# Row means through one-column products, one row sum moved between engines, and the output product begun with block 1

**Profile.** One profiled execution on the slowest core, in us unless ns is written; L12 is line 12 of the kernel. 1 busy time (PEld: TensorE's weight loads), 2 busy tenths in 40 slices (PEclk: granted clock), 3 DMA queues, 4 the chain that ended last, 5 costly groups with the idle time before them and its releaser, 6 DMA issues.

```text
span 51.6 us, 1034 instructions; the slowest of 8 cores (50.7 to 51.6 us)
## 1 busy us (share of the span) xinstructions
PE 44.8 (87%) x370; PEld 39.0 (76%) x370; DVE 36.8 (71%) x95; ACT 29.2 (57%) x62; POOL 2.7 (5%) x12
## 2 busy tenths in 40 slices
PE   3999895999999999989999999999999999992000
PEld 3665593899999973652999799999999999990000
DVE  0879412559998998979856989928999996027920
ACT  4500202365588999989979997379997930000000
POOL 4800400000000000000000000000000000000400
PEclk9999999999999999999999999999999999999995
DMA  0298989999999899999999997300000000000032
GB/s 0 84 310 183 233 232 286 362 210 244 429 413 398 296 381 308 324 333 238 270 305 260 321 302 273 146 22 0 0 0 0 13 0 0 0 0 0 0 102 101
DMA packets 3317, 9.52 MB, mean 184 GB/s; under 512 B 496, under 2 KB 752, under 8 KB 3184
## 3 DMA queue, kind: packets, MB, share of 16 engines
q1 hardware_dynamic: 3312, 9.46, 59.0%
HBM read 9.19 MB, written 0.26 MB: 183 GB/s over the span
## 4 chain that ended last, share of the span: by engine, by line
issue 81%; DMA 6%; DVE 4%; POOLq 1%; POOL 1%; DVEq 1%
DMA x_sb<-x 6%; DVE stats L451 1%; DVE xc L454 1%; POOLq L53 1%; POOL rstd L275 1%; DVE probs L673 1%; DVEq L53 1%; DVE mv L452 0%; DVE vare L455 0%; POOLq L274 0%
## 5 line engine op out<-in xcount | busy, mean ns | idle before, releaser
L683 PE MATMUL t_bank<-const-bfloat16-1.0 128*128 128x256 bf16 x23 | 5.0, 403 | 0.8 <-PEq L1000 0.8
L472 DVE TENSOR_REDUCE mx<-s_bank 128x4 f32<-128x512 f32 x8 | 5.2, 685 | 0.1
L925 PE MATMUL s_bank<-down_split,qst 128*128 128x256 f32 x24 | 5.2, 284 | 0.0
L546 DVE TENSOR_TENSOR down_split<-down_sb,down_split 128x512 fp32r<-128x512 f32 x8 | 5.2, 684 | 0.0
L925 PE MATMUL t_bank<-down_split,qst 128*128 128x256 f32 x24 | 5.2, 281 | 0.0
L710 PE MATMUL o_bank<-wq_sb,xT 128*128 128x128 f32 x32 | 4.5, 284 | 0.2 <-ACT xT L285 0.2
L683 PEld LDWEIGHTS t_bank<-const-bfloat16-1.0 128*128 128x128 bf16 x23 | 3.1, 139 | 2.0 <-issue 0.7
L305 ACT ACTIVATE probs<-t_bank 128x512 f32<-128x512 f32 x8 | 4.5, 598 | 0.2 <-PE t_bank L763 0.2
L335 ACT ACTIVATE down_split<-down_sb 128x512 fp32r<-128x512 f32 x8 | 4.6, 621 | 0.0
L710 PEld LDWEIGHTS o_bank<-wq_sb,xT 128*128 128x128 f32 x32 | 3.9, 191 | 0.5 <-ACT xT L285 0.5
L925 PEld LDWEIGHTS s_bank<-down_split,qst 128*128 128x128 f32 x24 | 4.2, 188 | 0.0
(11 more groups left out here) (122 smaller groups left out, 96.8 us busy)
## 6 DMA issues: line engine op xcount, KB each, us to landing
up_sb<-up SPq DMA_DIRECT2D x4, 512.0 KB, 14.8
down_sb<-down SPq DMA_DIRECT2D x4, 512.0 KB, 19.9
small_sb<-small SPq DMA_DIRECT2D x1, 1296.0 KB, 12.4
wq_sb<-wq SPq DMA_DIRECT2D x4, 256.0 KB, 7.0
wo_sb<-wo SPq DMA_DIRECT2D x2, 512.0 KB, 9.3
keys_sb<-keys SPq DMA_DIRECT2D x2, 256.0 KB, 5.9
affine_sb<-affine SPq DMA_DIRECT2D x1, 512.0 KB, 20.8
x_sb<-x SPq DMA_DIRECT2D x1, 256.0 KB, 3.1
```

The source lines that it names most:

```text
L472: nc.vector.reduce_max(mx[:, j, 4 * n:4 * n + 4], s_bank[n][:, :].rearrange("p (n k) -> p n k", n=4), AX.X).then_inc(s_done, 1)
L546: nc.vector.tensor_tensor(down_split[:, 1, m], down_sb[:, m], down_split[:, 0, m].bitcast(FP32), ALU.subtract).then_inc(down_low[m], 1)
L683: nc.tensor.matmul(b[:, 0:2 * P], ones[:, 0:P], ones, start=True, stop=True)
L925: last = nc.tensor.matmul(y_bank[n][:, 0:OUT_HALF], h_split(part, slice(m, m + 1))[:, 0, :], down_split[:, w, m, halves[n]], start=(m + pa ...
```

**Timings so far.**

| | before |
|---|---|
| time, median of 2 runs | 52.89 us (52.88 to 52.9) |
| the profiled execution's own time | 53.4 us |
| its span on the slowest core | 51.6 us (cores: 50.7 to 51.6) |
| PE busy | 44.8 us, 87% |
| DVE busy | 36.8 us, 71% |
| ACT busy | 29.2 us, 57% |
| PE busy from 24 to 44 us of the span | 20.00 of 20 us |
| granted TensorE clock there | 1.00 |

**Reference program.**

```python
x = x + tanh(g_xattn) * xattn(layernorm(x), ctx)     # x: 8 x 128 x 512
x = x + tanh(g_ffn) * ffn(layernorm(x))
# xattn: 32 heads of 16, 8 key heads, softmax, then out @ Wo (512 x 512)
# ffn(h): u = relu(h @ up_w)**2 @ down_w             # 512 -> 1024 -> 512
#         lat = (h @ fc1_w) @ expert_w * (sum of the two largest of h @ gate_w)
#         return layernorm(u + lat @ fc2_w) * gamma + beta
```

**Modification.** The sums become one column for each block (`wo_mean` is 128 x 4), and `average_out(j)` multiplies block j's `oT` with that column: four products of one column each, straight to the layout that VectorE adds up. The memset, ScalarE's copy and the transpose go. `sum_wo(0)` on ScalarE moves from ahead of the exponentials of blocks 2 and 3 to behind them; `sum_wo(3)` moves from ScalarE to VectorE, between `take_sums(3)` and `head_outputs(2)`; VectorE now centres block 1 and ScalarE block 0. The output product begins with block 1.

```diff
-        wo_mean = sb("wo_mean", [P, KT, MEAN])
+        wo_mean = sb("wo_mean", [P, KT])
...
             take_max(2)
-            act.wait_ge(pool_const, 4)
-            sum_wo(0)
             take_sums(1)
             exponentials(2, 0)
             exponentials(2, 1)
             exponentials(3, 0)
             exponentials(3, 1)
             take_sums(2)
-            centre(1)
+            sum_wo(0)
+            centre(0)
             centre(2)
-            sum_wo(3)
             take_out(2)
             take_out(3)
...
-            act.wait_ge(mean_parts, 1)
-            nc.scalar.activation(means[:, :], a_bank[1][:, 0:P], ACT.Copy).then_inc(mean_evac, 1)
...
             take_out(1)
-            centre(0)
+            centre(1)
             sum_wo(2)
             take_sums(3)
+            sum_wo(3)
             head_outputs(2)
             head_outputs(3)
             centre(3)
...
-            chained(nc.vector.reduce_sum(mean_off[:, :], a_bank[1][:, P:2 * P:MEAN], AX.X))
+            chained(nc.vector.reduce_sum(mean_off[:, :], a_bank[1][:, 0:KT], AX.X))
...
-                opens, closes = j == 0, j == (3, 2)[n]
+                opens, closes = j == 1, j == (3, 2)[n]
...
+            def average_out(j):
+                pe.wait_ge(maxT_ready[BLOCKS - 1], 1)
+                pe.wait_ge(wo_summed[j], 1)
+                pe.wait_ge(oT_ready[j], 1)
+                last = nc.tensor.matmul(a_bank[1][:, j:j + 1], oT[:, j, :], wo_mean[:, j:j + 1], start=True, stop=True)
+                if j == KT - 1:
+                    last.then_inc(mean_full, 1)
...
             weigh_values(2)
+            average_out(1)
             weigh_values(3)
             transpose_sums(2)
+            add_out(1, 0)
+            transpose_sums(3)
+            add_out(1, 1)
+            transpose_out(2)
             add_out(0, 0)
-            transpose_sums(3)
-            add_out(1, 0)
-            transpose_out(2)
+            transpose_out(3)
             add_out(0, 1)
-            transpose_out(3)
-            add_out(1, 1)
             add_out(2, 0)
             add_out(3, 0)
             add_out(3, 1)
             add_out(2, 1)
-
-            for k in range(KT):
-                rows = slice(k * MEAN, (k + 1) * MEAN)
-                last = nc.tensor.matmul(a_bank[1][rows, 0:P], wo_mean[:, k, :], oT[:, k, :], start=True, stop=True,
-                                        tile_position=(0, k * MEAN))
-            last.then_inc(mean_parts, 1)
+            average_out(0)
+            average_out(2)
+            average_out(3)
...
             last.then_inc(x2_full, 1)
-            pe.wait_ge(mean_evac, 1)
-            nc.tensor.transpose(a_bank[1][:, P:2 * P], means[:, :], ident[:, :]).then_inc(mean_full, 1)
             pe.wait_ge(lat_ready, 1)
```

More of the change, by code:

```diff
@@ L38 @@
 VW = 2 * HD
-MEAN = 32
 GQ = GROUP // 2 * P
@@ L130, in flamingo_block @@
         out_sb = probs[:, 2, 0, :]
-        means = probs[:, 3, 1, 0:P]
         relu = wq_sb[:, 0:2].rearrange("p j k c -> p (j k c)").rearrange("p (m t) -> p m t", m=MT)
@@ L180, in flamingo_block @@
         attended, x2T_ready = sem("attended"), sem("x2T_ready")
-        mean_parts, mean_evac, mean_full, mean_ready = (
-            sem("mean_parts"), sem("mean_evac"), sem("mean_full"), sem("mean_ready"))
+        mean_full, mean_ready = sem("mean_full"), sem("mean_ready")
         x2_full = sem("x2_full")
@@ L271, in _ @@
             nc.gpsimd.memset(v_ones[:, :, :], 1.0).then_inc(pool_const, 1)
-            nc.gpsimd.memset(wo_mean[:, :, :], 0.0).then_inc(pool_const, 1)
-            pool.wait_ge(pool_const, 4)
+            pool.wait_ge(pool_const, 3)
             pool.wait_ge(var_ready, 1)
@@ L316, in centre @@
                 act.wait_ge(wo_summed[j], 1)
-                nc.scalar.activation(wo_sb[:, j], wo_sb[:, j], ACT.Identity, bias=wo_mean[:, j, 0:1],
+                nc.scalar.activation(wo_sb[:, j], wo_sb[:, j], ACT.Identity, bias=wo_mean[:, j:j + 1],
                                      scale=float(D)).then_inc(wo_centred[j], 1)
@@ L347, in sum_wo @@
                 nc.scalar.activation(wo_copy[:, :], wo_sb[:, j], ACT.Copy, scale=-1.0,
-                                     accum_out=wo_mean[:, j, 0:1]).then_inc(wo_summed[j], 1)
+                                     accum_out=wo_mean[:, j:j + 1]).then_inc(wo_summed[j], 1)
             def take_values():
@@ L518, in sum_wo @@
                 dve.wait_ge(wo_in[j // per_wo], 16)
-                nc.vector.tensor_reduce(out=wo_mean[:, j, 0:1], in_=wo_sb[:, j], axis=AX.X, op=ALU.add,
+                nc.vector.tensor_reduce(out=wo_mean[:, j:j + 1], in_=wo_sb[:, j], axis=AX.X, op=ALU.add,
                                         negate=True).then_inc(wo_summed[j], 1)
@@ L523, in centre @@
                 dve.wait_ge(wo_summed[j], 1)
-                nc.vector.tensor_scalar(wo_sb[:, j], wo_sb[:, j], float(D), wo_mean[:, j, 0:1],
+                nc.vector.tensor_scalar(wo_sb[:, j], wo_sb[:, j], float(D), wo_mean[:, j:j + 1],
                                         ALU.mult, ALU.add).then_inc(wo_centred[j], 1)
@@ L592, in _ @@
             take_sums(0)
-            dve.wait_ge(pool_const, 4)
             sum_wo(1)
```

**Effect.** Slower: a run takes 1.0% more time than it did.

| | before | after |
|---|---|---|
| time, median (13 and 14 runs) | 53.16 us | 53.75 us (53.52 to 54.72) |
| ratio, with its 95% interval | | 1.0104 (1.0077 to 1.0131) |
| the profiled execution's own time | 53.4 us | 53.55 us |
| its span on the slowest core | 51.6 us | 51.8 us (cores: 50.9 to 51.8) |
| PE, DVE, ACT busy | 44.8, 36.8, 29.2 us | 44.6, 37.4, 28.5 us |

The change makes the kernel slower by 1.04%, which is 0.55 us of 53.16 (0.41 to 0.70). The kernel before came out 0.27 us above the median of its first two runs.

What follows compares the result with a forecast made beforehand. TensorE's chain, without a pause from 24 to 44 us, was taken as the bound; +0.45 (row sum) - 0.1 (exponentials) - 0.1 (mean) = +0.25 us gave 53.1 us, between 52.65 and 53.5 us.

Steps and rivals of the forecast that it cites:

- The exponentials' lead: ScalarE ahead of block 2's exponentials: one row sum fewer, about 0.1 us sooner, perhaps half eaten by block 3's one-column product.
- The row sum on VectorE: Block 3's 0.68 us sum ahead of head_outputs(2): quotient later, TensorE waits 0.4 to 0.5 us at transpose_out(2); +0.45 us.
- The mean: On TensorE, old products and transpose go; three one-column products behind the output product cost 0.3 to 0.5 us; net -0.1 us.
- The strongest way to the other side: Exponentials' lead carries through VectorE to the quotient, one-column products cost 0.05 us each, wait paid back: ends at 52.6 us.

**Why the prediction was wrong.**

The forecast was 53.1 us, 0.21 us above the 52.89 us known then, within 52.65 to 53.5; measured were 53.75 us, by the ratio 0.55 us above the kernel before. Of the 0.65 us by which it missed, 0.27 us is the level of the kernel before itself, 53.16 us in the longer series; the rest is a loss that was forecast too small. Its frame held: TensorE had no free stretch from 24 to 44 us (20.00 of 20 us busy before), and of the 0.56 us by which `expand` began later, counted from block 0's first exponentials, 0.51 us stood at VectorE's last statistics, close to the end of the kernel.

**The main cause** is two costs in TensorE's chain, each shown by a kernel that has it alone and by one that lacks it. VectorE's row sum, placed ahead of head_outputs(2), makes TensorE wait at transpose_out(2): alone it cost 0.31 us by the trace (ratio 1.0048), and moving it behind the quotients in the changed kernel gave 0.33 us back. The one-column products of the mean cost 0.24 us alone (ratio 1.0046), and putting the old mean back into the changed kernel gave 0.29 us back, 0.07 us of it through the wider buffer that came back with it. With both undone, what was left of the change took the time of the kernel before (ratio 0.9988; 0.11 us less by the trace).

**The exponentials' lead: right.** The forecast was 0.1 us, from ScalarE's row sum no longer standing ahead of them. Block 2's exponentials began 0.08 us earlier (4.67 against 4.75 us after block 0's first) in the changed kernel and in every one that kept its order. With the old mean in place block 3's weighing began 0.07 us earlier, and the kernel with the new order alone, both costs undone, ended 0.11 us earlier.

**The row sum on VectorE: the right wait, a little too large.** The forecast was +0.45 us at transpose_out(2), from 0.68 us of sum less the quotient's slack of 0.27 us, which is 0.41. The next instruction on VectorE begins 0.59 us, not 0.68, after the sum's start, since neighbours overlap; with the sum moved alone the transpose came 0.36 us later, and 0.31 us of that were left at the end (0.33 us in the changed kernel). This term was 0.12 to 0.14 us too high, and by luck hid a part of the miss that follows.

**The mean: the step that failed, with the wrong sign.** The forecast was -0.1 us; measured were +0.24 us alone and +0.29 us within the change. It came from "my estimate of 0.1 to 0.2 us each" for three products, against the 0.42 us of the old ones' records and a transpose of 0.12. A product of one column took 0.22 us: it still loads the 128 columns of `oT` as weights, and an fp32 product does that in two records. Its records came 0.11 us apart, exactly as close as those of the output product with 128 columns each (twenty loads, 0.11 us apart). The Trainium skill says, in "TensorE: Matmul & The Clock Gate", section "LDWEIGHTS (loading the stationary operand)", that a load's time goes with its columns. This trace agrees: a load of 128 columns took 0.19 us on the changed kernel's slowest core, one of 32 columns 0.11 us. Going from 128 moving columns to one saved nothing.

The old products were dearer than their records' 0.42 us too: they held TensorE for about 0.55 us. Three new ones took 0.66 us, and so put `expand` back by about 0.11 us instead of forward (3.01 against 2.90 us from the transpose of block 3 to `expand`), which the transpose that went then paid for. What remained was the fourth product, ahead of block 3's weighing. The forecast let it eat "perhaps half" of the exponentials' lead of 0.1 us, and its sum took the lead whole; it cost 0.21 us, three times the lead, and on TensorE and VectorE alike, since block 3's sums are taken from that weighing. The last 0.07 us came with the narrower buffer of the sums, which the forecast had not thought of: with the buffer as wide as before and no instruction changed, the last stretch, from the first contract_down product to the last statistics, took 0.07 us less of its 7.54.

The strongest way to the other side, one-column products at 0.05 us each with the lead carried through to the quotient, would have needed products more than four times as cheap (0.22 us measured).

**What to carry to other kernels.**

Where TensorE never pauses, price a small fp32 product by its weight load, not by its moving columns: with a 128 x 128 stationary operand, one column cost as much here as 128 (records 0.11 us apart in both). Before work is moved to an engine with idle time, find where that idle time lies; in the kernel before VectorE stood idle for 0.96 us behind the quotients and block 3's centring, and with the sum put right behind the quotients the new order was no slower than the kernel before, while in front of them the sum cost 0.3 us. Taking work off an engine that is not on the critical path gained nothing here: with the one-column mean alone, and so without ScalarE's copy, the loss of 0.24 us is about the products' 0.34 us less the transpose's 0.11.

**What the runs showed of the hardware.**

Addresses alone changed the pace of matmuls. Making the sums' buffer 496 bytes narrower shifted the buffers behind it, the split weights of the down product among them, and the 256-column products there went from 0.118 or 0.119 to 0.120 us apart: 0.07 us in a stretch of 7.46. The two kernels with the narrow buffer, the changed one and the one with the row sum behind the quotients, both had it (7.54 and 7.53 us), all with the wide one had not (7.44 to 7.47 us), and widening the buffer, with no instruction changed, took it away on all eight cores of one trace. What about the addresses does this was not tried.

The old products, eight records of 32 columns each, cost more than the 0.42 us that their records span, with 0.20 us of "issue" idle behind them. Their loads stand 0.31 us behind the last load of 128 columns, and the next such load 0.31 us behind their last, where neighbouring loads of 128 columns are 0.11 us apart (medians of eight cores). Four one-column products in their place took 0.89 us and moved `expand` by 0.34 us, so the old ones held TensorE for about 0.55 us.
